# Layer 1's edge mask in groups of 6 destinations by 150 columns, with the K and V projections dealt evenly among its batches

## The chip, the cores and the metric

One NeuronCore of a Trainium2 chip. The metric is device time in microseconds of one execution of the program; 3 runs of the kernel before are given. The engines are named as the profile names them: PE (TensorE matmuls) and PEld (its weight loads), DVE (VectorE), ACT (ScalarE), POOL (GpSimd), SP (SyncE, which issues most DMAs).

## What is computed

Two graph attention layers on 3125 nodes with 128 features and 103125 edges sorted by destination, a residual and a layer norm:

```python
def transformer_conv(x, src, dst, Wq, bq, Wk, bk, Wv, bv, Ws, bs, H, C, concat):
    q = (x @ Wq + bq).reshape(n, H, C)
    k = (x @ Wk + bk).reshape(n, H, C)
    v = (x @ Wv + bv).reshape(n, H, C)
    alpha = jnp.einsum('ehc,ehc->eh', q[dst], k[src]) / jnp.sqrt(jnp.float32(C))
    amax = segment_max(alpha, dst)
    p = jnp.exp(alpha - amax[dst])
    denom = segment_sum(p, dst) + 1e-16
    out = segment_sum(p[:, :, None] * v[src], dst) / denom[:, :, None]
    out = out.reshape(n, H * C) if concat else out.mean(axis=1)
    return out + x @ Ws + bs
h = relu(transformer_conv(x, ..., H=4, C=128, True))
out = transformer_conv(h, ..., H=2, C=128, False)
return layernorm(x + out)
```

## The kernel before, in words

The attention is dense: for 125 destinations at a time the scores against all 3125 sources are computed, and a mask is added that holds the logarithm of how often an edge occurs (a very negative number where it doesn't). That mask, 3125 by 3125 f32 with some padding, is made once, stored in DRAM as `mask_scratch` and loaded by both layers. `mask_and_projections` makes it, and makes layer 1's K and V beside it; then two calls of `attention` follow with `projections2` between them. The change is in `mask_and_projections` alone.

**The mask.** Destinations go in windows of `WD` = 5. A window has 2 times 128 slots of edges (`KW` = 2, one slot per partition). An edge's source is split into a block number and a column within `CB` = 128; the row number is the destination's place in the window times `CA` = 25 blocks plus the block, so 125 rows (`ROWS`). DVE writes two one-hot matrices per 128 slots, of rows and of columns (`batch`, line 612, one operation each for a batch of `WB` = 8 windows; the row one-hots lie 126 wide), and PE multiplies them (line 756), which leaves the counts of 125 rows by 128 columns of each window in PSUM. A batch is 16 matmuls and fills two PSUM banks. ACT takes the logarithm (line 448) into one of three buffers `log`, and SP stores it with two DMAs (line 419), whose pieces are 128 f32 of one row. There are 79 batches (`NBAT`). PSUM holds two batches (`PAIRS`), the one-hots three (`HOTS`): PE's batch b waits for ACT's logarithm b-2, DVE's one-hots b for PE's batch b-3, ACT's logarithm b for the store of b-3.

**The units.** K and V of layer 1 are made in 53 units that ride along with the batches from `KV_FROM` = 11: 28 of K (4 heads by 7 pieces of 500 columns, the seventh 125) and then 25 of V (128 rows by 512). A unit is an f32 product on PE (line 720 for K; for V line 725 and then the bias row as another f32 product with a row of ones, line 727), its f16 rounding on ACT (`unit(m, 0)`, lines 459 and 461, the high part), a product with minus the identity that leaves the remainder in PSUM (line 736, the low part), and ACT's second rounding. Two PSUM banks take turns, so a unit waits for the end of the unit two before it. What sets the order is the program text: each engine's list is

```python
# PE, batch b:  matmuls of b; unit(m); unit_low(m - 1)
# ACT, batch b: logarithm(b); unit(m, 0); unit(m - 1, 1)
m = b - KV_FROM
return None if m < 0 or m % KV_EVERY == KV_EVERY - 1 else m - m // KV_EVERY
```

so four of five batches carry a unit, all of K before all of V.

**Around it.** DVE has other work at given batches: the largest feature (after b=1), the slots of the other windows (`slot_values`, after 3), bounds, scales of the weights (after 5, 8, 10, which wait for PE or ACT), `row_values` (lines 601 to 602, four times), and a check of the slots (lines 642 to 648, after 20 and 22). POOL is idle in the batches.

## Time and profile before

| | |
|---|---|
| runs | 1983.31, 1984.8, 1986.21 us; median 1984.8 |
| the profiled execution's own time | 1983.26 us, its span 1981.4 us |
| mean granted PE clock | 0.969 of full |
| busy over the span | PE 1828.9 us (92%), PEld 1340.5, DVE 1569.7, ACT 1254.4, POOL 1137.0 |
| one-hots on DVE, line 612 | 2 times 79, 1198 and 1215 ns (median) |
| PE's batches, line 756 | 1264 matmuls |
| the mask's stage | from the start to the first mask load of `attention`, at 263.15 us |

The shares of the whole span speak of the attention, which is the larger part. The stage that the change touches is the first 263 us, and is read in windows of its own.

### The profile page before, as it was taken

How to read it: one execution, taken by the hardware profiler on the slowest of the kernel's cores; microseconds unless marked ns; L12 is line 12 of the kernel's file. 1: busy time of each engine (PE TensorE's matmuls, PEld its weight loads, DVE VectorE, ACT ScalarE, POOL GpSimd, SP SyncE). 2: the span in 40 equal slices, each digit the busy share in tenths (PEclk: the TensorE clock that was granted, in tenths of full speed). 3: DMA queues.
4: the chain of work that ended last, by engine and by line, in shares of the span. 5: the costliest groups of instructions: out<-in, count | busy, mean ns of one | idle time of the engine just before them, and what ended most of it. 6: DMA issues, size and time to landing. Idle time of an engine off the chain costs nothing. (4 is left out here: it accounts for less than half of the span.)

```text
span 1981.4 us, 44657 instructions
## 1 busy us (share of the span) xinstructions
PE 1828.9 (92%) x14891; PEld 1340.5 (68%) x14891; DVE 1569.7 (79%) x4569; ACT 1254.4 (63%) x2081; POOL 1137.0 (57%) x1458
## 2 busy tenths in 40 slices
PE   2789969999999999999999999859799999999997
PEld 2555537777777777777777777636567777777776
DVE  5899848888888888888888888522588888998886
ACT  2577646777677767777777777511166666766666
POOL 4000016777777777777677767601267777767775
PEclk8799979999999999999999999969899999999999
DMA  6587767778878877888777778570279999899896
GB/s 149 137 208 198 185 141 142 147 154 160 151 143 156 154 151 148 154 156 152 148 155 154 152 147 145 107 214 1 63 147 168 181 176 168 179 179 171 178 174 112
DMA packets 771276, 302.46 MB, mean 153 GB/s; under 512 B 657124, under 2 KB 751056, under 8 KB 767799
## 3 DMA queue, kind: packets, MB, share of 16 engines
q1 hardware_dynamic: 767143, 295.60, 74.9%
q10 hardware_dynamic: 3266, 2.36, 0.5%
q8 instruction: 123, 2.02, 0.4%
q0 software_dynamic: 640, 1.63, 0.3%
q14 instruction: 104, 0.85, 0.1%
HBM read 93.75 MB, written 48.45 MB: 72 GB/s over the span
## 5 line engine op out<-in xcount | busy, mean ns | idle before, releaser
L1449 PE MATMUL score_l<-KT,QT_l 128*128 128x512 f16 (+2 forms) x3150 | 773.0, 356 | 12.6 <-DVE piece_max_l L1302 12.1
L1302 DVE CUSTOM_DVE_ANT_0 prob_l<-score_l,mask_l 125x512 f32<-125x512 f32 (+2 forms) x1050 | 641.9, 614 | 168.9 <-PE score_l L1449 164.5
L1151 POOL TENSOR_TENSOR prob_parts_l<-prob_l,prob_parts_l 125x512 f16<-125x512 f32 x600 | 722.4, 1235 | 16.7 <-ACT prob_parts_l L1230 16.7
L1221 ACT ACTIVATE prob_l<-prob_l,neg_max_l 125x1024 f32<-125x1024 f32 (+1 forms) x450 | 524.6, 1166 | 125.0 <-DVE neg_max_l L1310 124.9
L1480 PE MATMUL output_l<-V,prob_flipped_l 128*128 128x256 f16 x2400 | 459.5, 272 | 3.2 <-DMA prob_flipped_l<-prob_parts_l 3.2
L1482 PE MATMUL output_l<-V,prob_flipped_l 128*128 128x128 f16 x2400 | 427.4, 219 | 0.0
L1236 ACT CAST probT_l<-transposed_l 128x375 f16<-128x375 f32 x450 | 209.9, 466 | 336.7 <-PE transposed_l L1474 336.7
L1139 POOL CAST QT_l<-q_now_l 128x125 f16<-128x125 f32 x150 | 54.0, 360 | 576.6 <-ACT q_now_l L1208 576.6
L1449 PEld LDWEIGHTS score_l<-KT,QT_l 128*128 128x128 f16 x3150 | 281.5, 99 | 149.1 <-issue 24.1
L1230 ACT CAST prob_parts_l<-prob_l 125x1024 f16<-125x1024 f32 x300 | 310.0, 1034 | 0.1
L1288 DVE SCALAR_TENSOR_TENSOR mask_l<-mask_l 125x512 f32<-125x512 f32 (+2 forms) x350 | 296.7, 851 | 7.4 <-DMA mask_l<-mask_scratch 7.4
L1315 DVE TENSOR_TENSOR probT_l<-transposed_l,probT_l 128x375 f16<-128x375 f32 x450 | 245.6, 546 | 65.4 <-ACT probT_l L1236 55.0
L1480 PE MATMUL output_l<-V,probT_l 128*128 128x256 f16 x1350 | 272.8, 274 | 12.1 <-DVE probT_l L1315 11.1
L1480 PEld LDWEIGHTS output_l<-V,prob_flipped_l 128*128 128x128 f16 x2400 | 233.7, 97 | 54.9 <-issue 4.7
L1482 PEld LDWEIGHTS output_l<-V,prob_flipped_l 128*128 128x128 f16 x2400 | 234.2, 98 | 28.5
L1482 PE MATMUL output_l<-V,probT_l 128*128 128x128 f16 x1350 | 247.3, 219 | 0.0
L1474 PE MATMUL transposed_l<-ident,prob_l 125*128 125x125 f32 (+1 forms) x1350 | 220.3, 271 | 10.7 <-ACT prob_l L1221 9.4
L1474 PEld LDWEIGHTS transposed_l<-ident,prob_l 125*128 125x128 f32 (+1 forms) x1350 | 172.4, 140 | 60.5 <-ACT prob_l L1221 9.1
L1480 PEld LDWEIGHTS output_l<-V,probT_l 128*128 128x128 f16 x1350 | 131.0, 97 | 108.6 <-DVE probT_l L1315 71.9
L1482 PEld LDWEIGHTS output_l<-V,probT_l 128*128 128x128 f16 x1350 | 131.9, 98 | 15.7
L756 PEld LDWEIGHTS mask_banks<-hot 128*125 128x125 bf16 x1264 | 89.8, 150 | 49.8 <-issue 39.2
L756 PE MATMUL mask_banks<-hot 128*125 128x128 bf16 x1264 | 93.8, 234 | 32.1 <-DVE hot L612 31.2
(170 smaller groups left out, 2008.3 us busy)
## 6 DMA issues: line engine op xcount, KB each, us to landing
mask_scratch<-log SPq DMA_DIRECT2D x79, 448.0 KB
mask_l<-mask_scratch SPq DMA_DIRECT2D x50, 448.0 KB
mask_l<-mask_scratch SPq DMA_DIRECT2D x24, 896.0 KB
mask_l<-mask_scratch SPq DMA_DIRECT2D x24, 471.2 KB
prob_flipped_l<-prob_parts_l SPq DMA_TRANSPOSE x600, 3.3
mask_l<-mask_scratch SPq DMA_DIRECT2D x24, 336.0 KB
hT_scratch<-rowsT_l SPq DMA_DIRECT2D x25, 250.0 KB, 3.5
hT<-hT_scratch SPq DMA_DIRECT2D x6, 1024.0 KB, 14.2
```

The lines of the kernel that those rows point to most:

```text
L756: ins = pe.matmul(window_counts(u, j), row_hot(b, j * KW + k), col_hot(b, j * KW + k), start=k == 0, stop=k == KW - 1, skip_group_check=True)
L1151: pool.tensor_tensor(parts[0:TP, 1, a:b], prob[:, h % 2, a:b], parts[0:TP, 0, a:b], ALU.subtract).then_inc(s_flo, 1)
L1221: act.activation(e, e, ACT.Exp, bias=neg_max[:, h % 2:h % 2 + 1], accum_out=total[:, h % 2, c:c + 1]).then_inc(s_exp, 1)
L1230: act.copy(parts[0:TP, 0, a:b], prob[:, h % 2, a:b]).then_inc(s_fhi, 1)
L1236: act.copy(probT[:, q, 0, 0:n, 0:TP], flipped_in_psum(h, q, n)).then_inc(s_hi, 1)
L1288: dve.scalar_tensor_tensor(piece, piece, STEEP, piece, ALU.mult, ALU.min).then_inc(s_cleared, 1)
L1302: dve.tensor_tensor_reduce(out=prob[:, h % 2, a:b], in0=score_bank(h, p)[0:TP, 0:b - a], in1=mask[:, parity, a:b], scale=1.0, scalar=-3.0e ...
L1315: dve.tensor_tensor(probT[:, q, 1, 0:n, 0:TP], flipped_in_psum(h, q, n), probT[:, q, 0, 0:n, 0:TP], ALU.subtract).then_inc(s_t, 1)
L1449: last = pe.matmul(score_bank(h, p)[:, 0:b - a], QT[:, h % 2, i, :], KT[:, h, j, a:b], start=n == 0, stop=n == len(products) - 1)
L1474: last = pe.transpose(flip_bank(h, q)[0:w, i * TP:(i + 1) * TP], prob[:, h % 2, b * C:b * C + w], ident[0:TP, 0:TP])
L1480: pe.matmul(O[:, 0:2 * C], hi, V[:, b, h, :, :].rearrange("p a c -> p (a c)"), start=start, stop=False, skip_group_check=True)
L1482: return pe.matmul(O[:, 0:C], lo, V[:, b, h, 0, :], start=False, stop=stop, skip_group_check=True)
```

## The change

- `WD` = 6 and `CB` = 150: `CA` = 21 blocks, 126 rows; `WB` = 6 windows, so 36 destinations per batch and 87 batches. A batch is 12 matmuls with 150 columns; three windows fill 450 of a bank's 512 columns. The weights of a matmul are read 128 wide (two columns more than the 126). The mask's row in DRAM is 3150 f32 wide instead of 3200, and a piece of a store is 150 f32.
- `hots(d)`: one operation makes the row (column) one-hots of two batches; `hot` holds three pairs.
- V's bias: POOL splits the scaled bias row into three bf16 parts on partitions 0, 32 and 64 of `bias_parts`; PE adds them with one bf16 product against `pick`, in place of the f32 product.
- The units run from batch 15 to 85, unit m at batch 15 + m * 70 // 52; 4 of K first, then V and K in turn.
- 150 is no power of two, so the block number of a source is found with two f32 operations in place of a shift.
- `x_rows`, `up` and POOL's bias scratch lie in K's room (heads 0 and 3); ACT waits for `s_parts` before K of head 3, PE before V, ACT for `s_pad` before V.
- Some of the work around the batches moves to other batch numbers.

```diff
-WD = 5
-CB = 128
+WD = 6
+CB = 150
-WB = 8
+WB = 6
+PAIR = 2
+BIG = 1.5 * 2.0 ** 23
-LARGEST_AFTER, LISTS_AFTER, SCALE_AFTER, ROOT_AT, KV_FROM, CHECK_AFTER = 1, 3, 5, 7, 11, 20
-LISTS_AT = (9, 11, 13, 15)
-KV_EVERY = 5
+LARGEST_AFTER, LISTS_AFTER, BOUNDS_AT, SCALE_AFTER, ROOT_AT, KV_FROM, CHECK_AFTER = 1, 3, 4, 7, 8, 15, 17
+LISTS_AT = (10, 12, 14, 16)
+LOG_SPLIT = ((0, 112), (112, ROWS))
...
-            return hot[:, b % HOTS, n * ROW_PAD:n * ROW_PAD + ROWS]
+            at = (b % PAIR * WB * KW + n) * ROWS
+            return hot[:, b // PAIR % HOTS, at:at + C]
...
+        order = [("K", n) for n in range(KU - NT + 1)]
+        for t in range(NT):
+            order += [("V", t)] + ([("K", KU - NT + 1 + t)] if t < NT - 1 else [])
+        LAST_AT = NBAT - 2
+        unit_of = {KV_FROM + m * (LAST_AT - KV_FROM) // (UNITS - 1): m for m in range(UNITS)}
...
-                    if m == KU and part == 0:
+                    if kind == "V" and part == 0:
                         act.wait_ge(s_pad, 1)
+                        if h == H1 - 1:
+                            act.wait_ge(s_parts, 6)
...
+                pool.tensor_copy(bias_high[0], bias).then_inc(s_part, 1)
+                pool.wait_ge(s_part, 2)
+                pool.tensor_copy(bias_parts[0:32, :], bias_high[0][0:32, :]).then_inc(s_parts, 1)
+                pool.tensor_tensor(bias_left, bias, bias_high[0], ALU.subtract).then_inc(s_part, 1)
...
-                    link(dve.tensor_scalar(digit[:, a:b], got[1][:, a:b], int(math.log2(CB)), None, ALU.arith_shift_right))
+                    link(dve.tensor_scalar(digit[:, a:b], got[1][:, a:b], 1.0 / CB, 0.5 / CB - 0.5, ALU.mult, ALU.add))
+                    link(dve.tensor_scalar(digit[:, a:b], digit[:, a:b], BIG, BIG, ALU.add, ALU.subtract))
...
+                def hots(d):
+                    windows = range(d * PAIR * WB, min((d + 1) * PAIR, NBAT) * WB)
+                    for i in range(2):
+                        dve.wait_ge(s_rel[i], windows[-1] // C + 1)
+                    wait(dve, s_cnt, PAIR * (d - HOTS + 1))
...
                 for b in range(NBAT):
-                    batch(b)
+                    if b % PAIR == 0:
+                        hots(b // PAIR)
...
-                    if b == ROOT_AT + 3:
+                    if b == ROOT_AT + 5:
                         scales.scale_columns(dve, link)
...
+                        pe.wait_ge(s_parts, 6)
                         pe.matmul(psum[0:r, :], xT[:, 0, t * C:t * C + r], Wv_sb[:, 0, :], start=True, stop=False,
                                   skip_group_check=True)
-                        ins = pe.matmul(psum[0:r, :], ones_row[:, 0:r], bv_sb[0:1, :], start=False, stop=True,
+                        ins = pe.matmul(psum[0:r, :], pick[:, 0:r], bias_parts[:, :], start=False, stop=True,
```

PE in the later part of the batches, in the order of its program. Before (line 756 is a batch, 725 and 727 a V unit and its bias, 736 the low part of the unit before it; x32 are two batches with no unit between):

```order
L756 MATMUL mask_banks<-hot 125x128 x16
L725 MATMUL mask_banks<-Wv_sb,xT 128x512
L727 MATMUL mask_banks<-bv_sb,ones_row 128x512
L736 MATMUL mask_banks<-V,minus_ident 128x512
L756 MATMUL mask_banks<-hot 125x128 x32
```

Now (line 806 is a batch, 769 a K unit, 774 and 776 a V unit and its bias, 786 the low part):

```order
L806 MATMUL mask_banks<-hot 128x150 x12
L769 MATMUL mask_banks<-xT,Wk_sb 128x500
L786 MATMUL mask_banks<-V,minus_ident 128x512
L806 MATMUL mask_banks<-hot 128x150 x24
L774 MATMUL mask_banks<-Wv_sb,xT 128x512
L776 MATMUL mask_banks<-bias_parts,pick 128x512
L786 MATMUL mask_banks<-KT,minus_ident 128x500
```

Before, this part held V units alone; now V and K units alternate throughout, and 18 of the 52 steps from unit to unit hold two batches.

DVE ahead of the first units. Before (`rel` is `row_values`, `bk_sb` and `bq_sb` are the scaled bias columns):

```order
L612 TENSOR_TENSOR hot<-row_iota,rel 128x2016
L612 TENSOR_TENSOR hot<-col_iota,rel 128x2048
L602 TENSOR_SCALAR rel<-mask_banks 128x512
L252 TENSOR_TENSOR bk_sb<-bk_sb,mask_banks 128x4
L252 TENSOR_TENSOR bq_sb<-bq_sb,mask_banks 128x4
L612 TENSOR_TENSOR hot<-row_iota,rel 128x2016
```

Now:

```order
L660 TENSOR_TENSOR hot<-row_iota,rel 128x3024
L660 TENSOR_TENSOR hot<-col_iota,rel 128x3600
L649 TENSOR_SCALAR rel<-mask_banks 128x512
L660 TENSOR_TENSOR hot<-row_iota,rel 128x3024
L660 TENSOR_TENSOR hot<-col_iota,rel 128x3600
L649 TENSOR_SCALAR rel<-mask_banks 128x512
L256 TENSOR_TENSOR bk_sb<-bk_sb,mask_banks 128x4
L256 TENSOR_TENSOR bq_sb<-bq_sb,mask_banks 128x4
```

A pair of operations now serves two batches, and the bias columns stand one pair and one `row_values` later behind the PE products that they read.

## Rows read from the trace of the kernel before

**Rows 1.** Windows: engines' busy time, PE clock, DMA share in three stretches.

```profile
82.00:105.00 23.00, 18.70 (x175) 12.41 (x173) 22.93 (x23) 19.93 (x27) 0.00 (x0) 1.00 0.86 215
112.00:164.00 52.00, 46.15 (x443) 31.86 (x441) 52.00 (x48) 46.42 (x63) 0.00 (x0) 1.00 0.90 227
164.00:256.00 92.00, 90.74 (x658) 49.37 (x655) 74.73 (x66) 63.24 (x86) 0.00 (x0) 1.00 0.74 184
```

**Rows 2.** Timeline of DVE in the K units: start us, us, engine, line, operation.

```profile
142.55 1.19 DVE L612 TENSOR_TENSOR hot<-row_iota,rel 128x2016 bf16<-128x2016 f16 x1
...
144.81 1.19 DVE L612 TENSOR_TENSOR hot<-row_iota,rel 128x2016 bf16<-128x2016 f16 x1
```

**Rows 3.** Timeline, 112 to 117 us: one step from K unit to K unit.

```profile
113.56 1.10 PE L720 MATMUL mask_banks<-xT,Wk_sb 128*128 128x500 f32 x2 [0.20 <-ACT KT L459]
...
114.70 1.25 ACT L459 ACTIVATE KT<-mask_banks,bk_sb 128x500 f16<-128x500 f32 x2 [0.19 <-PE mask_banks L720]
...
116.00 1.10 PE L720 MATMUL mask_banks<-xT,Wk_sb 128*128 128x500 f32 x2 [0.20 <-ACT KT L459]
```

**Rows 4.** Timeline, 201 to 205 us: one step from V unit to V unit.

```profile
201.02 1.12 PE L725 MATMUL mask_banks<-Wv_sb,xT 128*128 128x512 f32 x2
...
202.08 1.12 PE L727 MATMUL mask_banks<-bv_sb,ones_row 1*128 1x512 f32 x2
...
203.13 0.39 PE L736 MATMUL mask_banks<-V,minus_ident 128*128 128x512 f16 x1
...
203.23 1.07 ACT L461 CAST V<-mask_banks 128x512 f16<-128x512 f32 x2 [0.97 <-PE mask_banks L727]
203.36 1.09 PE L756 MATMUL mask_banks<-hot 128*125 128x128 bf16 x16
...
204.36 1.12 PE L725 MATMUL mask_banks<-Wv_sb,xT 128*128 128x512 f32 x2
```

**Rows 5.** Timeline of DVE: first one-hots, the bias columns, the check.

```profile
28.68 1.21 DVE L612 TENSOR_TENSOR hot<-row_iota,rel 128x2016 bf16<-128x2016 f16 x1
...
74.03 0.68 DVE L602 TENSOR_SCALAR rel<-mask_banks 128x512 f16<-128x512 f32 x1
77.48 0.16 DVE L252 TENSOR_TENSOR bk_sb<-bk_sb,mask_banks 128x4 f32<-128x4 f32 x1 [2.77 <-PE mask_banks L198]
...
77.74 1.21 DVE L612 TENSOR_TENSOR hot<-row_iota,rel 128x2016 bf16<-128x2016 f16 x1
...
102.08 0.82 DVE L642 TENSOR_SCALAR V<-V 128x1280 f32<-128x1280 f32 x1
...
105.86 1.20 DVE L612 TENSOR_TENSOR hot<-row_iota,rel 128x2016 bf16<-128x2016 f16 x1
```

**Rows 6.** Groups by line and shape to 270 us: count, busy us, mean ns.

```profile
L448 ACT ACTIVATE log<-mask_banks,tiny 125x1024 f32<-125x1024 f32 x79 | 87.0, 1113 | 46.2 <-PE mask_banks L756 44.6 <-issue 0.9 <-DMA mask_scratch<-log 0.4
L459 ACT ACTIVATE KT<-mask_banks,bk_sb 128x500 f16<-128x500 f32 x48 | 30.3, 676 | 2.4 <-PE mask_banks L720 2.0
...
L459 ACT ACTIVATE KT<-mask_banks,bk_sb 128x125 f16<-128x125 f32 x8 | 2.9, 368 | 0.0
...
L720 PE MATMUL mask_banks<-xT,Wk_sb 128*128 128x125 f32 x8 | 1.9, 318 | 0.7 <-ACT KT L459 0.6
```

**Rows 7.** Timeline, 100 to 113 us: PE behind the check.

```profile
108.34 1.94 PE L756 MATMUL mask_banks<-hot 128*125 128x128 bf16 x16 [4.92 <-DVE hot L612]
...
110.33 1.89 PE L720 MATMUL mask_banks<-xT,Wk_sb 128*128 128x500 f32 x2
```

**Rows 8.** Timeline, 250 to 300 us: the last logarithm, the first mask load.

```profile
255.99 1.11 ACT L448 ACTIVATE log<-mask_banks,tiny 125x1024 f32<-125x1024 f32 x1
...
263.15 1.62 SPq L1121 DMA_DIRECT2D mask_l<-mask_scratch  x4
```

**Rows 9.** The page: POOL's subtraction over 512 columns.

```profile
L1151 POOL TENSOR_TENSOR prob_parts_l<-prob_l,prob_parts_l 125x512 f16<-125x512 f32 x600 | 722.4, 1235 | 16.7 <-ACT prob_parts_l L1230 16.7
```

**Rows 10.** The page, DMA issues: KB each, median us from issue to landing.

```profile
hT_scratch<-rowsT_l SPq DMA_DIRECT2D x25, 250.0 KB, 3.5
```

More of the change, by code:

```diff
@@ L372, in row_hot, with window_counts, low_of @@
         def row_hot(b, n):
-            return hot[:, b % HOTS, n * ROW_PAD:n * ROW_PAD + ROWS]
+            at = (b % PAIR * WB * KW + n) * ROWS
+            return hot[:, b // PAIR % HOTS, at:at + C]
         def col_hot(b, n):
-            return hot[:, b % HOTS, HALF + n * CB:HALF + (n + 1) * CB]
+            at = HALF + (b % PAIR * WB * KW + n) * CB
+            return hot[:, b // PAIR % HOTS, at:at + CB]
         def counts(u):
-            return banks[0:ROWS, BANKS_PER * u:BANKS_PER * (u + 1), :]
-        def window_counts(u, j):
-            return bank[BANKS_PER * u + j * CB // 512][0:ROWS, j * CB % 512:j * CB % 512 + CB]
+            return banks[0:ROWS, BANKS_PER * u:BANKS_PER * (u + 1), 0:PER_BANK * CB]
+        def window_counts(u, j, rows=C):
+            return bank[BANKS_PER * u + j // PER_BANK][0:rows, j % PER_BANK * CB:(j % PER_BANK + 1) * CB]
         def unit_bank(m):
             return bank[5 + m % 2]
-        def unit_at(b):
-            m = b - KV_FROM
-            return None if m < 0 or m % KV_EVERY == KV_EVERY - 1 else m - m // KV_EVERY
+        order = [("K", n) for n in range(KU - NT + 1)]
[3 more added lines that the diff above has]
+        unit_of = {KV_FROM + m * (LAST_AT - KV_FROM) // (UNITS - 1): m for m in range(UNITS)}
+        def low_of(b):
+            return next((m - 1 for c, m in unit_of.items() if c == b and m > 0), UNITS - 1 if b == LAST_AT + 1 else None)
         def unit_parts(m):
-            if m < KU:
-                h, (a, b) = m // NP, PIECES[m % NP]
+            kind, t = order[m]
+            if kind == "K":
+                h, (a, b) = t // NP, PIECES[t % NP]
                 return [unit_bank(m)[:, 0:b - a]] + [KT[:, h, i, a:b] for i in range(2)]
-            t = m - KU
             r = width_of(t)
@@ L480, in _ @@
                     logarithm(b)
-                    m = unit_at(b)
-                    if m is not None and m < UNITS:
-                        unit(m, 0)
-                    if m is not None and 0 < m <= UNITS:
-                        unit(m - 1, 1)
+                    if b in unit_of:
+                        unit(unit_of[b], 0)
+                    if low_of(b) is not None:
+                        unit(low_of(b), 1)
                 act.wait_ge(s_late, 32)
@@ L602, in row_values @@
                     dve.tensor_scalar(window_values(0, n), psum_values(0), -FAR, FAR, ALU.max, ALU.min).then_inc(s_rel[0], 1)
[L604 to L617 removed]
+                def hots(d):
[3 more added lines that the diff above has]
+                    wait(dve, s_cnt, PAIR * (d - HOTS + 1))
+                    n = len(windows) * KW
+                    for kind, (iota, width) in enumerate(((row_iota, ROWS), (col_iota, CB))):
+                        values = rel[:, kind, windows[0] * KW:windows[0] * KW + n, :]
+                        dve.tensor_tensor(
+                            hot[:, d % HOTS, kind * HALF:kind * HALF + n * width].rearrange("e (n m two) -> e n m two", n=n, two=2),
+                            iota[:, :].rearrange("e (m two) -> e m two", two=2).unsqueeze(1).broadcast_to([C, n, width // 2, 2]),
+                            values.unsqueeze(2).broadcast_to([C, n, width // 2, 2]), ALU.is_equal).then_inc(s_hot, 1)
                 first_slots(0, 1)
@@ L717, in unit @@
                     psum = unit_bank(m)
-                    if m < KU:
-                        h, (a, b) = m // NP, PIECES[m % NP]
+                    kind, t = order[m]
+                    if kind == "K":
+                        h, (a, b) = t // NP, PIECES[t % NP]
                         ins = pe.matmul(psum[:, 0:b - a], Wk_sb[:, 0, h * C:(h + 1) * C], xT[:, 0, a:b], start=True, stop=True,
@@ L734, in unit_low @@
                     pe.wait_ge(s_hi, m + 1)
-                    r = C if m < KU else width_of(m - KU)
+                    kind, t = order[m]
+                    r = C if kind == "K" else width_of(t)
                     pe.matmul(psum, minus[0:r, 0:r], hi, start=False, stop=True, skip_group_check=True).then_inc(s_lowp, 1)
@@ L769, in _ @@
                     if b == KV_FROM:
[L770 removed]
+                        scales.wait_weights(pe)
                         pe.wait_ge(s_minus, 1)
[L772 to L777 removed]
+                    if b in unit_of:
+                        unit(unit_of[b])
+                    if low_of(b) is not None:
+                        unit_low(low_of(b))
                 pe.wait_ge(s_many, 1)
@@ L795, in general_batch @@
                         for j in range(BANKS_PER):
-                            pe.matmul(counts(u)[:, j, :], zeros[:, 0:ROWS], zeros[:, :], start=True, stop=False, skip_group_check=True)
+                            pe.matmul(counts(u)[:, j, :], zeros[:, 0:ROWS], zeros[:, 0:PER_BANK * CB], start=True, stop=False, skip_group_check=True)
                         CS = NCH // SLOW
```

120 lines of the change are left out of this document (63 added, 57 removed).

## The prediction

> **What bounds the kernel now.** I read the windows first, then the timelines of two short pieces, then single rows. The change touches only the mask's stage, which ends when the attention issues its first mask load at 263.15 us [rows 8]; what follows reads the same data and I leave its length as it is. In the stage two limits follow each other. From 112 to 164 us DVE is busy for 52.00 of 52 us and PE for 46.15; from 164 to 256 us PE is busy for 90.74 of 92 and DVE for 74.73 [rows 1]. So the first part is bound by the one-hots: a batch's two operations start 2.26 us apart from the next batch's (142.55 to 144.81) [rows 2]. The second is bound by the V units: a step from unit to unit takes 3.34 us (201.02 to 204.36), of which the V product takes 1.06, the f32 bias product 1.05, the low part 0.23 and the batch 1.00 [rows 4]. Neither engine is used well in the other's part, and that is what dealing V among K can win.
>
> Before the units start there is a third part in which DVE also does other work: batch 11's one-hots start at 77.74, 49.06 us after the first at 28.68 [rows 5]. Eleven batches at 2.26 account for 24.8 of these, 24.3 are other work and waits.
>
> A fourth limit is seen only where DVE is late, at 112 to 117 us: K units there start 2.44 us apart (113.56, 116.00), and both the PE's unit and ACT's pair wait for each other [rows 3]. That is the loop through two PSUM banks: K's product 1.10, a gap of 0.04 to ACT, ACT's high part of this unit and low part of the last 1.25, 0.05 back to PE, which may then begin the next unit. It doesn't count now; it is what I expect to bind afterwards.
>
> **The change, part by part.** All durations are from one execution, whose own time is 1983.26 us; that is 1.5 below the median of the runs, 1984.8.
>
> *One-hots.* A pair of batches now has 24 times 126 and 24 times 150, 6624 elements, in two operations; a batch had 4064 in two. By elements 2.26 becomes 3.68; if each operation had a fixed part as large as the smallest row's 0.16 [rows 5], it would be 0.32 + 1.94 * 1.63 = 3.48. I take 3.6, nearer to the row scaled, so 1.8 per batch.
>
> *Start.* Unit 0 stands behind batch 15 and so behind 8 pairs: 28.8 us. The other work was 24.3; the bias columns' wait of 2.77 [rows 5] goes, because the pair and the `row_values` now ahead of it cover PE's small products; one more `row_values` adds 0.6 of its 0.68 [rows 5]; the extra operation of the block numbers, 256 and 1024 wide, adds 1.0 (0.82 for 1280 [rows 5], and a second start). That makes 28.7 + 28.8 + 23.1 = 80.6. Two batches on PE follow, 0.82 each: a batch of 16 took 1.00 [rows 4], 12 are 0.75 by count and 0.88 by columns, and I take the middle, for no row has 150 columns. Unit 0 then starts at about 82.3. The Trainium skill, page "TensorE: Matmul & The Clock Gate", section "Back-to-back issue gap", gives about 81 ns for each of a stream of 128-column matmuls with their weight loads; the trace has 62 here, and by the page an estimate for the stage would be some 6 us longer.
>
> *Units.* There are 52 steps, 34 with one batch and 18 with two. In a single step the loop of rows 3 binds. ACT's pair is now one K and one V rounding, 1.16, the mean of 1.25 [rows 3] and 1.07 [rows 4]. From a K unit: 1.10 + 0.04 + 1.16 + 0.05 = 2.35. From a V unit: 1.06 to the bias product, 0.39 for that as bf16 (it has the shape and type class of the low part's 0.39 [rows 4]), then 0.03 + 1.16 + 0.05, together 2.69. ACT's logarithm, 1.11 now and 1.01 for 900 columns (0.82 ns per column by the two K widths, 676 and 368 ns [rows 6]), fits beside PE's product. In a step with two batches PE itself binds: product 1.0, low part 0.23, two batches 1.64 make 2.87 from a K unit; with 1.06 and 0.23 in place of 1.0 it is 3.16 from a V unit. The table has 17 single steps from each kind, 11 double from K and 7 from V: 40.0 + 45.7 + 31.6 + 22.1 = 139.4. Four K units of 125 columns save about 0.6 each (their two products take 0.32 each [rows 6] and overlap, against 1.10 for the pair of 500), so 137.0.
>
> Two terms add. DVE's check, 3.8 us (102.08 to 105.86) [rows 5], now falls between the first units, and PE has no one-hots in hand there: it waited 4.92 for it before. Behind that wait PE ran at half clock: a batch took 1.94 and a K product 1.89 [rows 7], 1.65 more than usual. Before, slack in PE hid that; now I charge it. 137.0 + 3.8 + 1.7 = 142.5, so unit 52 starts at 224.8. The DVE side asks for less, 36 pairs at 3.6 less half of one, 127.8, and 5.6 of other work.
>
> *End.* Unit 52 (1.3), the low part, batch 86 and 0.2 bring the last logarithm to 227.3. From its start to the first mask load passed 7.16 us (255.99 to 263.15) [rows 8], now 7.06. The stage ends at 234.4, 29 us earlier.
>
> *Costed at nothing.* POOL's six operations on the bias come after the weights are scaled, at about 68 (five pairs and 21 of the other work behind 28.7), and take at most 7.4 us (1.235 each [rows 9]); the first V unit comes at about 98, four steps, the check and the half clock behind 82.3. PE's wait for them stands ahead of all later batches, and without those 20 us of cover each us would be on the path. ACT's wait for the padding: DVE sets it behind the pair of batches 20 and 21, about 97, V's first rounding is due at 99; the cover is 2 us, and a miss costs what it misses by, once. K of head 3 comes late. DVE's wait for PE in `hots` has three pairs of slack. Of SP, 87 pairs of stores in place of 79 are issued, no queue is reordered.
>
> Forecast: 1983.3 - 29 = 1954 for the profiled execution; on the median **1955 us**.
>
> **The stores.** A batch was 1000 pieces of 512 bytes, a DMA share of 0.90 over 23 batches in 52 us [rows 1], 2.04 us of 16 engines per batch. Now there are 756 pieces of 600 bytes: 1.54 by count, 1.81 by bytes. My units' mean is 142.5 over 70 batches, 2.04 per batch, so neither end binds, and loads of the mask run a tile ahead.
>
> **The rivals.**
>
> *The stores bind (slower).* 600-byte pieces at multiples of 600 no longer begin on 256-byte boundaries. If a piece costs by the 256-byte lines that it touches, 3.31 on average against 2, a batch takes 2.04 * 756 * 3.31 / 2000 = 2.55 us. From 82.3 the last logarithm comes 71 * 2.55 = 181 later, and the stage ends near 270.5: 7 us late, **1992**. It decides from about 2.0 us per batch on, and loses the whole gain at 2.45. Against it: `hT_scratch` is stored in 500-byte pieces at multiples of 500, and 250 KB of them land in 3.5 us among the attention's transfers [rows 10]. For it: those are few, this is a stream, at 0.90 of the engines already. The Trainium skill, page "DMA: Bandwidth & Descriptors", section "How a descriptor splits into AXI transactions", says that a transaction must start on a 256-byte boundary and that the bytes ahead of an unaligned start cost too. No row here prices that for writes; by that rule this rival would be the outcome. Chance 0.10.
>
> *DVE stays the bound (faster).* If ACT's and PE's loop hides, the one-hots end at 80.6 + 127.8 + 5.6 = 214, the last logarithm starts 1.2 later and the stage ends at 222.3: 1983.3 - 41 = 1942, 1944 on the median. Against it stand the mutual waits of rows 3, and V's steps are longer than those. Chance 0.09.
>
> *The clock.* PE was at full clock in three stretches [rows 1] and at half behind its longest wait [rows 7]. If the loop's gaps bring three more such stretches, each costs about 1.7 to 2: 1961. Against it: PE's busy share of a step, about 2.2 of 2.5 us, is that of 112 to 164 us. Chance 0.13.
>
> *The change doesn't spread the units.* The order shows that it does; the program fixes it.
>
> **How the numbers follow.** The forecast has 0.68. Faster by over 0.2% (4 us, about what runs of this kernel can tell) holds for it, DVE's and the clock's rival, 0.90, less 0.01 for a surprise; a partly binding store gives 0.02 for the same, and 0.09 stay for slower. The unknown prices move the sum little: 3.48 or 3.68 for a pair changes the start by 1, a batch of 0.75 or 0.88 on PE the doubles by 2.5. The range goes from DVE's rival to beyond the clock's, 1943 to 1966, and leaves the stores' out.
>
> **What would show it.** Right: no f32 bias product; the pair of one-hot operations near 3.6 us; steps between units of 2.3 to 2.7 and 2.9 to 3.2, with ACT waiting for PE's products and PE for ACT's roundings; DVE waiting for PE's counts in the later batches; the first mask load near 234 us; the attention as long as before. Wrong: ACT's logarithm waiting for `mask_scratch`, steps of 2.5 per batch (stores); DVE without gaps to its end (DVE); a granted clock of half in the units; or a longer attention, which would be the mask's loads.

## The result, and the profile after

The changed kernel takes **1971.25 us** (median of 9 runs, 1967.34 to 1979.65), the kernel before 1983.63 (9 runs, 1982.02 to 1986.21): a ratio of 0.9935, 95% interval 0.9926 to 0.9943. It is faster, by 12 us where 29 were forecast, and outside the range of 1943 to 1966. The profiled execution has an own time of 1970.59 us and a span of 1968.5.

The stage ends at its first mask load, as before, now at 253.61 us against 263.15 [rows 8] and a forecast of 234.4. What follows it takes 1714.9 us (before 1718.2; over the profiles below 1714.9 to 1722.2, and 1725.5 in pieces640), so the miss lies in the stage. That spread of some 7 us behind the stage is also why the stage's end, and not the time of a single run, is compared below. The windows of after, as [rows 1], with one shorter stretch:

```profile
core 0: us, PE busy (x) PEld busy (x) DVE busy (x) ACT busy (x) POOL busy (x), PEclk, DMA share, GB/s
82.00:105.00 23.00, 16.70 (x123) 11.51 (x122) 22.88 (x18) 13.93 (x19) 0.00 (x0) 0.84 0.64 168
112.00:164.00 52.00, 43.41 (x352) 28.38 (x351) 44.83 (x26) 40.74 (x60) 0.00 (x0) 0.97 0.84 209
164.00:230.00 66.00, 56.52 (x452) 36.58 (x450) 55.77 (x31) 53.87 (x76) 0.00 (x0) 0.97 0.85 212
164.00:256.00 92.00, 70.82 (x560) 45.62 (x559) 63.55 (x40) 68.11 (x99) 0.71 (x2) 0.93 0.81 202
```

From 112 us on no engine is full any more: PE 43.41 of 52, DVE 44.83, ACT 40.74. DMA moves 209 to 212 GB/s at a share of 0.84, where it had moved 227 at 0.90 [rows 1], so it doesn't look full either. Something waits in a ring. The list of waits from 80 to 252 us, its first lines:

```profile
engine line waited for: us in total, times, longest us
DVE hot L660 <- PE mask_banks L806: 19.4, 11, 3.7
ACT log L474 <- DMA mask_scratch<-log: 17.5, 23, 2.3
PEld mask_banks L786 <- issue: 14.5, 48, 0.7
PEld mask_banks L774 <- ACT V L490: 14.2, 13, 2.7
ACT log L474 <- PE mask_banks L806: 13.8, 10, 4.1
PEld mask_banks L769 <- ACT KT L488: 12.0, 17, 2.1
PE mask_banks L774 <- ACT V L490: 11.6, 13, 2.5
```

ACT's logarithm waits 23 times for the store that has to free its buffer; before, this was 0.4 us in all [rows 6]. One such place on the timeline of after, 150 to 156 us, shows how the rest hangs on it:

```profile
150.41 1.77 PE L806 MATMUL mask_banks<-hot 128*128 128x150 bf16 x24
...
152.90 0.98 PEld L806 LDWEIGHTS mask_banks<-hot 128*128 128x128 bf16 x12 [0.32 <-ACT log L474]
...
153.79 1.01 ACT L474 ACTIVATE log<-mask_banks,tiny 126x900 f32<-126x900 f32 x1 [1.07 <-DMA mask_scratch<-log]
...
154.70 0.67 ACT L488 ACTIVATE KT<-mask_banks,bk_sb 128x500 f16<-128x500 f32 x1
155.26 0.59 ACT L490 CAST V<-mask_banks 128x512 f16<-128x512 f32 x1
...
155.89 1.12 PE L774 MATMUL mask_banks<-Wv_sb,xT 128*128 128x512 f32 x2 [1.81 <-ACT V L490]
```

The logarithm stands idle for 1.07 us although its counts (the second of the two batches that PE began at 150.41) have been there since about 152.2. The two roundings are queued behind it on ACT, and PE's next V product needs the second of them, so PE waits 1.81 us. DVE's wait for PE at the top of the list I read as the same delay one engine on, since DVE's next one-hots need a buffer that PE has read.

The instructions cost what was forecast. The pair of one-hots in the units, answering to [rows 2], is 3.60 us from start to start:

```profile
148.93 1.73 DVE L660 TENSOR_TENSOR hot<-row_iota,rel 128x3024 bf16<-128x3024 f16 x1 [0.41 <-PE mask_banks L806]
...
150.58 2.03 DVE L660 TENSOR_TENSOR hot<-col_iota,rel 128x3600 bf16<-128x3600 f16 x1
...
152.53 1.73 DVE L660 TENSOR_TENSOR hot<-row_iota,rel 128x3024 bf16<-128x3024 f16 x1
```

The groups to 270 us, as [rows 6], have the logarithm at 1015 ns (forecast 1.01 us) and the bias product at 391 (forecast 0.39):

```profile
L474 ACT ACTIVATE log<-mask_banks,tiny 126x900 f32<-126x900 f32 x87 | 87.3, 1015 | 51.6 <-PE mask_banks L806 33.7 <-DMA mask_scratch<-log 17.5
...
L776 PE MATMUL mask_banks<-bias_parts,pick 96*128 96x512 bf16 x24 | 9.4, 391 | 0.0
```

And the stage's end, as [rows 8], from the timelines of ACT and SP:

```profile
244.98 1.01 ACT L474 ACTIVATE log<-mask_banks,tiny 126x900 f32<-126x900 f32 x1 [2.27 <-DMA mask_scratch<-log]
...
246.89 1.01 ACT L474 ACTIVATE log<-mask_banks,tiny 126x900 f32<-126x900 f32 x1 [0.17 <-DMA mask_scratch<-log]
...
253.61 3.45 SPq L1170 DMA_DIRECT2D mask_l<-mask_scratch  x4
```

The miss of 19.2 us has three places. Unit 0 starts at 86.14 in place of 82.3 (3.8 late). Unit 52 starts at 241.31, so the 52 steps took 155.2 where 142.5 were forecast (12.7). From there to the last logarithm passed 5.6 in place of 2.5 (3.1, with the 2.27 above in it), and the last 6.72 us are 0.3 less than the 7.06 taken.

### The profile page after: what moved, and what is told of

Read it like the earlier page. It is cut to its first block and busy times, and to the rows that moved or that the text cites. A ratio compares the mean times of both kernels' runs of the same rounds, so it can differ in the third digit from the quotient of the medians.

```text
span 1968.5 us, 44251 instructions
## 1 busy us (share of the span) xinstructions
PE 1800.7 (91%) x14646; PEld 1329.6 (68%) x14646; DVE 1552.4 (79%) x4501; ACT 1251.6 (64%) x2089; POOL 1148.3 (58%) x1467
## 5 line engine op out<-in xcount | busy, mean ns | idle before, releaser
L1364 DVE TENSOR_TENSOR probT_l<-transposed_l,probT_l 128x375 f16<-128x375 f32 x450 | 245.7, 546 | 65.6 <-ACT probT_l L1285 55.3
L474 ACT ACTIVATE log<-mask_banks,tiny 126x900 f32<-126x900 f32 x87 | 87.3, 1015 | 51.6 <-PE mask_banks L806 33.7
L806 PE MATMUL mask_banks<-hot 128*128 128x150 bf16 x1044 | 89.4, 243 | 26.6 <-DVE hot L660 26.0
```

Of the source, the lines that this page charges most:

```text
L806: ins = pe.matmul(window_counts(u, j), row_hot(b, j * KW + k), col_hot(b, j * KW + k), start=k == 0, stop=k == KW - 1, skip_group_check=True)
L1364: dve.tensor_tensor(probT[:, q, 1, 0:n, 0:TP], flipped_in_psum(h, q, n), probT[:, q, 0, 0:n, 0:TP], ALU.subtract).then_inc(s_t, 1)
```

## The experiments

The theory after this profile: the stores bind, though not by the price of a packet. The rivals: too few buffers of any kind (logs, PSUM banks), an order of the units that does not suit, the start. All runs stand in one table, from one profile each; "first one-hot" is a start on DVE; "unit 0" and "unit 52" are the starts of their first matmul on PE (the expectations take unit 52 by its second matmul, 0.47 us later); "end" is the first mask load; the packet is the mean of the store's packets from 112 to 230 us, "landing" the mean from the issue of a batch's first store to the last completion of its stores there; the time is the median of the kernel's runs, most of which had one.

| label | first one-hot | unit 0 | unit 52 | end | packet ns | landing us | time us |
|---|---|---|---|---|---|---|---|
| before | 28.68 | 81.64 | 251.17 | 263.15 | 32.4 | 4.07 | 1983.6 |
| the change | 30.81 | 86.14 | 241.31 | 253.61 | 38.0 | 4.93 | 1971.3 |
| after_again | 31.25 | 86.75 | 237.83 | 249.39 | 36.9 | 4.75 | 1972.7 |
| logs4 | 30.04 | 85.39 | 230.57 | 241.76 | 44.6 | 6.53 | 1964.9 |
| banks3 | 30.44 | 86.73 | 235.12 | 246.95 | 37.9 | 4.99 | 1969.9 |
| both | 30.31 | 85.31 | 231.77 | 243.47 | 45.4 | 6.97 | 1967.5 |
| k_first | 29.37 | 84.81 | 240.83 | 251.48 | 38.6 | 5.00 | 1973.4 |
| bias_f32 | 29.88 | 86.08 | 252.35 | 264.34 | 42.2 | 5.46 | 1983.1 |
| b_bias | 29.09 | 82.74 | 235.36 | 246.12 | 32.2 | 4.18 | 1968.2 |
| b_bias_turns | 28.65 | 82.02 | 234.69 | 245.32 | 32.2 | 4.23 | 1966.4 |
| pieces640 | 30.48 | 85.43 | 224.60 | 234.98 | 37.4 | 4.64 | 1962.4 |
| cb152_logs4 | 30.81 | 86.52 | 226.39 | 235.81 | 36.7 | 4.62 | 1958.3 |
| cb160 | 29.51 | 84.93 | 227.23 | 236.85 | 37.8 | 4.08 | 1958.0 |
| cb160_logs4 | 30.27 | 85.83 | 227.20 | 237.38 | 37.8 | 4.21 | 1958.7 |
| cb160_shift24 | 30.61 | 86.20 | 247.36 | 258.38 | 44.6 | 5.42 | 1981.3 |
| cb160_bias_f32 | 29.86 | 85.61 | 246.78 | 256.26 | 38.1 | 3.95 | 1975.8 |
| cb160_k_first | 29.45 | 84.84 | 226.75 | 235.38 | 37.8 | 3.97 | 1957.2 |
| pool_short | 30.65 | 86.31 | 249.17 | 260.80 | 43.2 | 5.59 | 1983.3 |
| cb160_pool_short | 30.74 | 87.15 | 229.04 | 238.67 | 37.9 | 4.06 | 1960.2 |
| cb160_banks3 | 31.17 | 86.85 | 219.77 | 228.98 | 37.6 | 4.08 | 1950.5 |

### More buffers

```diff
-LOGS = 3
+LOGS = 4
```

> A fourth buffer for the logarithms, nothing else. Theory S (the stores of bursts of batches hold ACT back, because a store lands 4 to 7 us after its issue and only three buffers are there): ACT's 17.5 us of waits for mask_scratch fall under 5, and the first mask load comes at 238 to 246 us in place of 253.6. Theory L (the loop of units through two PSUM banks between PE and ACT sets the pace; the waits for stores only fill its gaps): the waits fall too, but the first mask load stays at 250 us or later, and PE waits longer for ACT's roundings.

```diff
-            return bank[5 + m % 2]
+            return bank[5 + m % 2] if m < 4 else bank[5 + (m + 1) % 3]
-                    wait(pe, s_lo, m - 1)
+                    wait(pe, s_lo, m - 1 if m < 4 else m - 2)
```

> Units take turns over three PSUM banks from the fifth on, three log buffers as in the change. Theory L: PE's 20 us of waits for ACT's roundings fall under 5 and the first mask load comes before 244 us. Theory S: ACT's waits for the stores stay at 15 us or more, and the first mask load stays at 249 us or later.

The two edits together:

> Four log buffers and three PSUM banks for the units. If stores and loop each cost, this is earlier than either alone: DVE then is busy nearly throughout and the first mask load comes at 225 to 235 us. If only one of them does, it comes within 2 us of that one alone. If the DMA engines themselves are full (1.9 us of 16 engines per batch), not before 235 us.

A fourth log buffer brings the end forward by 11.9 us, a third bank by 6.7, both together (10.1) no more than the log buffer alone. Against the second profile of the change (after_again, below), which ends at 249.39, these are 7.6, 2.4 and 5.9: the log buffer's gain stands, the third bank's is not clear of that variation. The end of banks3, 246.95, lies between what the two theories expected. Windows of logs4:

```profile
112.00:164.00 52.00, 45.53 (x380) 30.28 (x381) 49.96 (x29) 44.76 (x65) 0.00 (x0) 1.00 1.09 228
164.00:230.00 66.00, 59.00 (x488) 38.74 (x487) 55.60 (x32) 57.66 (x84) 0.00 (x0) 1.00 1.05 226
```

The DMA share is over 1 (packets' times overlap) at 226 to 228 GB/s, and the packets have grown from 38.0 to 44.6 ns: with more buffers the stores fill all engines, and the third bank then has nothing to win. In banks3 alone ACT still waits 20.8 us for its stores, which was the sign of theory S; in logs4 it waits 7.2, where under 5 were expected. So the stores are what binds, first by the time until a buffer is free, and behind that by what they can move. Why that is so little, 228 GB/s, these three do not say.

### The parts of the change

The change with the f32 bias product, and with all K ahead of all V:

```diff
-                        ins = pe.matmul(psum[0:r, :], pick[:, 0:r], bias_parts[:, :], start=False, stop=True,
+                        ins = pe.matmul(psum[0:r, :], ones_row[:, 0:r], bv_sb[0:1, :], start=False, stop=True,
```

> The change with V's bias as an f32 product again (POOL's parts are made and unused). If PE and the units' loop are on the path, each V step grows by 0.66 (single) or 0.83 us (double), 17 us in all: first mask load at 264 to 271 us. If the stores set the pace and PE has slack, it grows by under 6 us: before 260.

```diff
-        order = [("K", n) for n in range(KU - NT + 1)]
-        for t in range(NT):
-            order += [("V", t)] + ([("K", KU - NT + 1 + t)] if t < NT - 1 else [])
+        order = [("K", n) for n in range(KU)] + [("V", t) for t in range(NT)]
```

> The change with all K units first and V after, at the same batches. My step prices make the sum of the steps nearly the same (K steps 2.4 and V steps 2.7 whichever comes first): within 4 us of the change's 253.6 us for the first mask load. If the turn taking is what wins, 260 us or later.

The kernel before with the bf16 bias alone (the reverse of the first diff, with POOL's six operations), and with V dealt among K from the eleventh unit as well:

```diff
+        order = [("K", n) for n in range(10)]
+        for i in range(KU - 10 + NT):
+            v = (i + 1) * NT // (KU - 10 + NT)
+            order.append(("V", v - 1) if v > i * NT // (KU - 10 + NT) else ("K", 10 + i - v))
```

> The kernel before with the bf16 bias product alone, everything else as it was. In the stretch of V units PE is the bound at 3.34 us per step; it falls to about 2.7 by the loop, 3.4 in place of 4.3 for steps of two batches: 13 to 17 us, first mask load at 246 to 250 us. If another limit (the stores, the loop) takes over at once: after 256 us.

> The kernel before with the bf16 bias product, and V dealt among K from the eleventh unit on, at the same batches. With the cheap bias both kinds of steps cost about 2.5 us on the average and DVE asks 2.26 per batch: I expect the first mask load within 3 us of that of b_bias. If the turns are a gain of their own: 5 us or more earlier.

The bf16 bias by itself moves the end from 263.15 to 246.12: 17 us, more than the whole change. Turns add 0.8 there, and in the change the old order ends at 251.48, between the two profiles of the new one (253.61 and 249.39): no difference is seen. Windows of b_bias:

```profile
112.00:164.00 52.00, 46.57 (x426) 32.20 (x427) 51.95 (x48) 45.83 (x62) 0.00 (x0) 0.96 0.88 221
164.00:230.00 66.00, 62.69 (x558) 41.61 (x558) 66.00 (x60) 57.17 (x76) 0.00 (x0) 1.00 0.90 227
```

DVE is busy for 66.00 of 66 us: without the long V units the one-hots bind to the end. That is the limit that groups of 6 by 150 should lift, and the change with them ends 7.5 us later than b_bias (3.3 in its second profile). The end of bias_f32, 264.34, is at the near edge of what its first expectation gave, but it does not price the bias, since its packets are slower too (42.2 ns); nor does k_first price the order. Both were repeated below where the stores do not bind.

### Where a piece begins

First the change with four log buffers and pieces of 160 columns at a pitch of 160:

```diff
-    mask_dram = nc.dram_tensor("mask_scratch", (NBAT * WB * WD, CA * CB), F32, kind="Internal").ap()
+    mask_dram = nc.dram_tensor("mask_scratch", (NBAT * WB * WD, CA * 160), F32, kind="Internal").ap()
...
-                blocks = mask_dram.rearrange("(w j) (a b) -> (j a) w b", j=WD, b=CB)
+                blocks = mask_dram.rearrange("(w j) (a b) -> (j a) w b", j=WD, b=160)
```

> The change with four log buffers, and every piece of a store widened from 150 to 160 columns, so 640 bytes, at multiples of 640 (128-byte aligned; 6.7% more bytes; the columns of the mask in DRAM are shifted, so the output is not the reference's). If unaligned starts cost, a piece takes less than the 38 ns of 600 bytes and the first mask load comes 5 us or more before that of logs4 (241.8). If pieces cost by their bytes, a piece takes about 40 ns and it comes 0 to 8 us later than that.

More bytes, and the end is at 234.98, 6.8 us ahead of logs4. Then the same pieces by the tiling itself, with three and four log buffers, and pieces of 608 bytes:

```diff
-CB = 150
+CB = 160
```

> The change with CB = 160 in place of 150 and nothing else: 20 blocks, 120 rows, pieces of 640 bytes that begin at multiples of 640; three log buffers as in the change. 7 per cent more bytes per piece but 720 pieces per batch in place of 756; DVE's pair of one-hots is 24 times 280 in place of 24 times 276 elements. If what the change lost lies in the misaligned pieces, the stores drain at about 255 GB/s and the first mask load comes at 236 to 246 us, against 253.6 for the change. If it lies in the number of log buffers alone, it stays at 250 to 255 with ACT still waiting some 15 us for mask_scratch.

> CB = 160 and four log buffers: both of the things that the stores seem to lack, with the output of the reference. If the two account for the loss, no logarithm waits for its store, the steps between units are those of the forecast, and the first mask load comes at 233 to 238 us, as with 640-byte pieces before; the run at 1955 to 1963 us, a ratio to before of 0.985 to 0.990, and below every other run so far. If some other thing binds (PE's and ACT's loop, the first units' late start), it comes no earlier than the 241.8 us of four buffers alone.

```diff
-CB = 150
+CB = 152
-LOGS = 3
+LOGS = 4
```

> CB = 152 and four log buffers: pieces of 608 bytes, a multiple of 32 and not of 64; 21 blocks as in the change. If multiples of 32 bytes suffice for the stores, the DMA engines move 245 GB/s or more in the busy stretch and the first mask load comes at 233 to 238 us. If they must be multiples of 64 or more, it stays at the 228 GB/s of 600-byte pieces, at 240 to 245 us.

All three end between 235.8 and 237.4. At 160 columns three log buffers do as well as four. 608-byte pieces, which begin at multiples of 32 and not all of 64, do as well as 640 (242 to 244 GB/s, where 245 had been expected). cb160_logs4 takes 1958.68 us (4 runs), a ratio to before of 0.987, interval 0.9853 to 0.9886. Then cb160 with everything moved on by 24 bytes, the length and the traffic as they were:

```diff
-    mask_dram = nc.dram_tensor("mask_scratch", (NBAT * WB * WD, CA * CB), F32, kind="Internal").ap()
+    mask_dram = nc.dram_tensor("mask_scratch", (NBAT * WB * WD * CA * CB + 16,), F32, kind="Internal").ap()
+    mask_dram = mask_dram[6:6 + NBAT * WB * WD * CA * CB].rearrange("(r c) -> r c", c=CA * CB)
```

> cb160 with the whole of mask_scratch moved on by 24 bytes, so that every piece is still 640 bytes long at a pitch of 640, and none begins at a multiple of 32. If it is the place where a piece begins that costs, the long packets come back (the mean over 41 ns or the longest 5 per cent over 75 ns, against 37.8 and 64 in cb160), ACT waits for mask_scratch for 10 us or more and the first mask load comes at 245 to 255 us. If it is the length of 600 bytes, or the traffic of the change as a whole, this run is as cb160: 237 us.

The end goes from 236.85 to 258.38, 3 us beyond the range expected, and the time from 1958.0 to 1981.3. Windows of cb160:

```profile
112.00:164.00 52.00, 47.51 (x394) 31.61 (x392) 51.13 (x30) 46.76 (x67) 0.00 (x0) 1.00 0.89 239
164.00:230.00 66.00, 61.17 (x500) 40.19 (x497) 55.51 (x31) 59.61 (x85) 0.00 (x0) 1.00 0.88 235
```

and of cb160_shift24:

```profile
112.00:164.00 52.00, 42.53 (x351) 28.13 (x349) 45.31 (x25) 40.93 (x58) 0.00 (x0) 1.00 0.93 209
164.00:230.00 66.00, 53.82 (x411) 34.29 (x412) 53.80 (x30) 53.30 (x74) 0.00 (x0) 0.97 0.88 203
```

Its first line of waits for a store, from 80 to 252 us:

```profile
ACT log L475 <- DMA mask_scratch<-log: 22.2, 31, 1.7
```

At the same DMA share 13% fewer bytes move, the packets take 44.6 ns in place of 37.8 with the slowest 5% from 84 ns on in place of 64, a batch lands after 5.42 us in place of 4.08, and ACT waits 22.2 us. This is the change's picture again, made by the place of the pieces alone: stores off 32-byte multiples hold up this stage. How much of the 16.8 us between the change and cb160 (12.5 in the change's second profile, below) is theirs is less sure. cb160 also has 120 rows and 720 pieces per batch in place of 126 and 756, and 608-byte pieces (126 rows) were not run with three buffers. With four buffers they end 6.0 us ahead of the 600-byte ones (cb152_logs4 against logs4), and ACT's waits for stores go from 7.2 us to 0.3. All pieces of cb160_shift24 begin off 32-byte multiples; of the change's, at multiples of 600, three in four do. Multiples of 16 alone were not tried.

> The change once more, unaltered, for a second profile. Its stores took 38 ns a packet in the first profile, those of two kernels with the same 600-byte pieces 42 to 44 (with f32 bias, with the short POOL chain), and these two ran 12 us longer. If the stores of 600 bytes vary from run to run, this profile may show another mean than 38 and the stage's end then moves with it (1 ns is some 2 us over the stage); if the slower stores come from those kernels' edits, it shows 38 and the first mask load at 252 to 255 again.

The second profile of the change has 36.9 ns, ends at 249.39, and its ACT waits 10.5 us for stores: the cost varies from run to run. (Its time is 2 us longer all the same; what follows the stage took 1721.2 us there.) Its packets are no longer than those of cb160, and a batch still lands after 4.75 us in place of 4.08; so the packets' own times don't hold all of the cost, and the time to landing shows it better. Not all of that difference is alignment: cb152_logs4, on 32-byte multiples and with the change's 126 rows, lands after 4.62. Whether the 42 to 43 ns of bias_f32 and pool_short are that variation or come from their edits is left open.

### POOL and the start

The change, and later cb160, with POOL's six operations cut to one:

```diff
-                pool.tensor_copy(bias_high[0], bias).then_inc(s_part, 1)
...
-                pool.tensor_tensor(bias_parts[64:96, :], bias_left[64:96, :], bias_high[1][64:96, :], ALU.subtract).then_inc(s_parts, 1)
+                pool.memset(bias_parts[:, :], 0.0).then_inc(s_parts, 2)
+                scales.wait_rows(pool)
+                pool.wait_ge(s_parts, 5)
+                pool.tensor_copy(bias_parts[0:32, :], bv_sb[0:32, :]).then_inc(s_parts, 1)
```

> The change with POOL's splitting of V's bias cut to one copy to bf16 (the two lower parts of the bias are left out, so V's bias is only good to bf16). It tells whether POOL's six operations at 68 to 79 us slow DVE's one-hots there. If they do, the operations that took 2.44, 2.59 and 2.43 us in the change take 1.73 and 2.03 as elsewhere, unit 0 starts 1 to 2 us earlier than 86.1 and the first mask load comes 1 to 2 us earlier than 253.6 us. If those one-hots are slow for another reason, nothing changes.

> cb160 with POOL's splitting of V's bias cut to one copy to bf16 (the two lower parts of the bias are left out, so V's bias is only good to bf16). In the change the short chain gave the one-hots at 73 to 77 us their usual 1.72 and 2.02 us back, and unit 0 stood where it did, since DVE then waited longer for PE. If that holds, unit 0 is within 0.7 us of cb160's 84.9 counted from the first one-hots (55.4 us after them), the packets are those of cb160, and the first mask load is within 3 us of 236.9. If POOL's operations delay the units, it is 1 to 2 us earlier throughout; if the 12 us by which pool_short came late were its edit's, it is 245 us or later.

In the change POOL's timeline reads:

```profile
68.11 2.04 POOL L586 CAST KT<-bv_sb 96x512 bf16<-96x512 f32 x1 [8.80 <-DVE bv_sb L248]
70.22 2.29 POOL L588 COPY bias_parts<-KT 32x512 bf16<-32x512 bf16 x1
72.49 1.08 POOL L589 TENSOR_TENSOR KT<-bv_sb,KT 96x512 f32<-96x512 f32 x1
73.63 2.00 POOL L591 CAST KT<-KT 96x512 bf16<-96x512 f32 x1
75.69 2.29 POOL L593 COPY bias_parts<-KT 32x512 bf16<-32x512 bf16 x1
78.06 1.16 POOL L594 TENSOR_TENSOR bias_parts<-KT 32x512 bf16<-32x512 f32 x1
```

and DVE's, from 69 to 80 us:

```profile
69.60 2.44 DVE L660 TENSOR_TENSOR hot<-col_iota,rel 128x3600 bf16<-128x3600 f16 x1
71.97 0.68 DVE L649 TENSOR_SCALAR rel<-mask_banks 128x512 f16<-128x512 f32 x1
72.57 2.59 DVE L660 TENSOR_TENSOR hot<-row_iota,rel 128x3024 bf16<-128x3024 f16 x1
75.08 2.43 DVE L660 TENSOR_TENSOR hot<-col_iota,rel 128x3600 bf16<-128x3600 f16 x1
79.85 0.69 DVE L649 TENSOR_SCALAR rel<-mask_banks 128x512 f16<-128x512 f32 x1 [2.34 <-PE mask_banks L758]
```

and with the short chain:

```profile
73.14 1.72 DVE L653 TENSOR_TENSOR hot<-row_iota,rel 128x3024 bf16<-128x3024 f16 x1
74.78 2.02 DVE L653 TENSOR_TENSOR hot<-col_iota,rel 128x3600 bf16<-128x3600 f16 x1
80.01 0.69 DVE L642 TENSOR_SCALAR rel<-mask_banks 128x512 f16<-128x512 f32 x1 [3.21 <-PE mask_banks L751]
```

POOL does lengthen the one-hots (2.59 against 1.72), and the timelines show how: they take turns. The one-hot that starts at 69.60, while POOL's cast runs, ends 1.89 us after that cast, where it takes 2.02 alone; the copy that POOL starts at 70.22, while that one-hot runs, ends 0.46 us after it. So each of the two seems to stand until the other is done (more on this at the end).

It costs nothing: without POOL's chain DVE's wait for PE grows from 2.34 to 3.21, and unit 0 stands 55.7 us behind the first one-hot in place of 55.3. With 160 columns it is 56.4 against 55.4, the packets as in cb160 and the end within 2 us of it. The late end of pool_short (260.80) is therefore in its stores (43.2 ns, 5.59 us to landing); the short chain lengthens no stores in the tiling of 160 columns, and whether it does at 600 bytes is open, as said above.

### The bias and the order where the stores do not bind

The first two diffs of the parts, made on cb160:

> cb160 with V's bias added by the f32 product of the kernel before. It prices the bf16 bias where the stores do not bind. By the forecast's steps each of the 25 V units takes 0.7 us longer (1.05 against 0.39) and PE or the loop binds there, so unit 52 comes 12 to 18 us later than in cb160 and the first mask load at 249 to 255 us. If the one-hots or the stores cover the product, it is under 243.

> cb160 with all K units ahead of all V units, at the same batches. By the forecast's steps the order costs nothing by itself (the sum over the steps is the same to 1 us), as long as the one-hots do not bind in one half and PE in the other: DVE needs 1.9 us a batch and the steps take 2.0 and 2.2 per batch, so the first mask load is within 3 us of cb160's 236.9. If the even turns are what makes the change faster, it comes 6 us later or more.

The f32 bias costs 19.4 us of the stage (256.26 against 236.85; 12 to 18 had been expected), the order nothing (235.38). The group in cb160_bias_f32, two instructions to a product:

```profile
L778 PE MATMUL mask_banks<-bv_sb,ones_row 1*128 1x512 f32 x48 | 26.9, 640 | 0.0
```

26.9 us against the 9.4 of the bf16 product are 17.5 us of PE's time, and would be so much of these 19.4.

### Past the change

cb160 with four log buffers and three banks for the units, the diff as in banks3:

> cb160 with four log buffers and, from the fifth unit on, three PSUM banks in turn for the units, so that a product need not wait for the roundings of the unit two before it. In cb160_logs4 PE's products wait some 15 us for ACT's roundings. If that loop is what binds once the stores do not, as the forecast's steps have it, unit 52 comes 4 to 12 us before 227.7 us and the first mask load at 226 to 234 us; DVE, busy for 130 of 141 us there, then sets the end. If the one-hots bind already, it moves by less than 3 us from 237.4.

It takes 1950.54 us (4 runs), a ratio to before of 0.9835, interval 0.9818 to 0.9851, and beats both kernels. Its windows:

```profile
112.00:164.00 52.00, 49.10 (x418) 32.97 (x418) 52.00 (x30) 49.76 (x72) 0.00 (x0) 1.00 0.95 256
164.00:230.00 66.00, 57.19 (x478) 38.29 (x475) 56.74 (x36) 58.61 (x85) 0.00 (x0) 0.96 0.90 244
```

The third bank, worth nothing beside the stores, brings the end from 237.38 to 228.98 here. From 112 to 164 us DVE is busy for 52.00 of 52: the one-hots bind.

## Why the prediction was wrong, point by point

- **The stores: the step that failed**, "so neither end binds". The price of a packet by bytes came out: 1.81 us of 16 engines per batch forecast, 1.80 measured (756 packets of 38.0 ns). In part that was luck, for the same 600-byte packets took 36.9 to 45.4 ns in the other runs. The step compared a mean share with a mean time per batch, and two things are not in a mean. Double steps put out two batches within 2.87 or 3.16 us, and three buffers must be free in time for that. A double and a single step, 3.16 + 2.35 = 5.5 us by the forecast, hold three batches, and the logarithm itself takes 1.0 of them; so by estimate a store has some 4.5 us to land. It took 4.07 before and 4.08 in cb160, but 4.93 in the change and 5.42 in cb160_shift24, where ACT waits. The steps show it: the seven singles that follow a V double take 3.50 us on average in the change and 2.45 in cb160. And pieces off 32 bytes met a ceiling, 228 GB/s in logs4 and both, where 640-byte pieces ran at 256.
- **The store-bound rival** named the right place, the unaligned piece, and the sign for the change (ACT's logarithm waiting for `mask_scratch`), with the wrong price and too small a chance (0.10). By 256-byte lines touched (3.31 at 600 bytes, 3.25 at 608, 3.0 at 640, 2 before) the packets would take 54, 53 and 49 ns against 32.4; they took 38.0, 36.7 and 37.8. The Trainium skill, page "DMA: Bandwidth & Descriptors", section "How a descriptor splits into AXI transactions", has transactions begin at 256-byte boundaries, which it words for reads, and counts beats of 32 bytes. The 256 does not show in these stores: by it the stage would have ended near 270, and 608-byte pieces would not be clean. Multiples of 32 do show, though no run ties them to the beats. The Trainium skill's page "Collectives: The Full Stack", section "Rules for kernel authors", asks for 32-byte alignment of the buffers of collectives, "Prevents HW read-modify-write"; for these stores cb160_shift24 (off 32, 44.6 ns) and cb152_logs4 (on 32, 36.7 ns) agree with the number, and no run here shows the mechanism. The `hT_scratch` row, 250 KB in 3.5 us [rows 10], was weak evidence against it: the stream differs by 0.9 us in landing, and only its buffers make that count.
- **The units' steps were right** where the stores leave them alone. In cb160 the 52 steps take 142.3 us (forecast 142.5); single steps from K and V take 2.45 and 2.60 (medians; forecast 2.35 and 2.69), double ones 2.82 and 3.05 (2.87 and 3.16). In the change the doubles are as long as in cb160 (means 3.09 and 3.04 against 3.12 and 3.05); the singles are 3.00 and 2.88 against 2.48 and 2.62, and over 17 of each that is the 13 us. That the loop through two banks binds behind that was right too: cb160_banks3 takes 132.9 for them.
- **The start**: the first one-hot came 2.1 us late (30.81 against 28.68; 28.65 to 29.09 in the three profiles with the old groups, 29.4 to 31.3 in those with the new), where 1.0 had been charged for the extra operation of the block numbers in all. And "the bias columns' wait of 2.77 goes" failed: it went from the bias columns to the `row_values` ahead of them, 2.34 us for PE.
- **Costed at nothing**: POOL's chain is free, as said. It takes 10.9 us in place of 7.4 at most, but ends at 79.2, and the first V product comes at 103.2, so the cover named was there. What the prediction didn't have is that it lengthens DVE's one-hots; PE's lateness covers that.
- **The end**: 3.1 us late, with the logarithm that waits 2.27 for its store.
- **The clock rival** was at most a small part. From 112 to 230 us the granted clock is 0.97 in the change and 1.00 in cb160, full rate being 2.4 GHz: of those 118 us some 7 at half clock, which can cost 3.5 at most. From 82 to 105 it is 0.84 against 0.93, at most 2 us more. banks3 has the waits (20.8 us) at a clock of 1.00, and the change's second profile ends 4.2 us earlier at the same two clocks (0.83 and 0.97).
- **The DVE rival** (1944) needs the loop and the stores gone. With both widened, cb160_banks3 comes to 1950.5.

By stage ends, read along one path of kernels (the sum holds by construction): 263.15 less 17.0 for the bias (b_bias), less 0.8 for the turns, less 8.5 for the groups at 160 columns (b_bias_turns to cb160), plus 16.8 from 160 columns back to 150, is 253.6.

## What to carry to other kernels

A tile size that saves an engine's time also sets where each DMA piece begins: multiples of 32 bytes were clean here and multiples of 600 were not, so a slightly larger tile can be the faster one (152 columns beat 150 by 7 us here with four buffers, 160 by 13 with three). A mean DMA share below 1 doesn't show that stores are hidden: compare the time from issue to landing with the time that the buffers cover in the shortest steps. And try a wider resource only after the one in front of it: the third bank gave 8 us where the stores were mended, and nothing beside a fourth log buffer where they weren't.

## What the runs showed of the hardware

- Stores whose pieces begin and end off 32-byte multiples of the tensor moved 228 GB/s at most, with the mean share of the 16 engines over 1 (logs4, both); on 32-byte multiples 256 at 0.95 (cb160_banks3). The median packet is the same (31 to 32 ns); with a fourth log buffer the mean of the first kind grew from 38.0 to 44.6 ns and the landing from 4.93 to 6.53 us (150 columns); the mean of the second kind stayed at 37.8 and its landing went from 4.08 to 4.21 (160 columns).
- POOL's casts of 96x512 and copies of 32x512 and DVE's one-hots (two 16-bit inputs) take turns. In all 19 profiles with the whole or the short chain, each such cast or copy that started while a one-hot ran ended 0.46 to 0.47 us after the one-hot did (70 of 70). Each one-hot that started while a POOL operation of the chain ran ended a fixed time after it: 1.89 us where it takes 2.03 alone, 1.59 where 1.73, and 1.07 to 1.08 where 1.19 to 1.22 (53 of 53, each 0.11 to 0.14 us less than alone). So what these instructions take beyond their usual time is waiting, and it isn't small: in b_bias a one-hot took 2.73 us in place of 1.20.
